# Casting DMAs of the wide layers' weights read from the copy in SBUF

### Which function is being tuned?

```python
def _cross_attention(q_in, kv_in, wq, bq, wk, bk, wv, bv, wo, bo, bias_k, bias_v):
    qh = (q_in @ wq + bq).reshape(b, q_len, H, K)      # H, K = 16, 128
    kh = (kv_in @ wk + bk).reshape(b, t, H, K)
    vh = (kv_in @ wv + bv).reshape(b, t, H, K)
    ...                                                # one learned key and value more
    weights = jax.nn.softmax(jnp.einsum('bqhk,bthk->bhqt', qh, kh) / scale, axis=-1)
    ctx = jnp.einsum('bhqt,bthk->bqhk', weights, vh).reshape(b, q_len, H * K)
    return ctx @ wo + bo
# twice: x = x + _cross_attention(layer_norm(x), xf, ...)
```

### Which lines change?

The casting DMA of each of the 16 groups takes its source from the group's slot of `qkv_full` in SBUF, and GpSimd waits for that copy's load ahead of the issue. Sizes, slots, and the waits of the other engines stay.

```diff
@@ def load_high(self, pool, g, qk_done, v_done):
         if g >= self.QKV_RING:
             pool.wait_ge(qk_done, 2 * (g - self.QKV_RING + 1))
             pool.wait_ge(v_done, g - self.QKV_RING + 1)
-        pool.dma_start(self.qkv[g % self.QKV_RING][:, 0], self.qkv_dram[g]
+        pool.wait_ge(self.qkv_in[g % 2], 16 * (g // 2 + 1))
+        pool.dma_start(self.qkv[g % self.QKV_RING][:, 0], self.qkv_full[:, g % 2]
                        ).then_inc(self.high_in[g % self.QKV_RING], 16)
```

### What does the profiler show before the change?

One profiled execution on the slowest core, in us unless ns is written; L12 is line 12 of the kernel. 1 busy time (PEld: TensorE's weight loads), 2 busy tenths in 40 slices (PEclk: granted clock), 3 DMA queues, 4 the chain that ended last, 5 costly groups with the idle time before them and its releaser, 6 DMA issues. The chain is left out here.

```text
span 347.4 us, 6319 instructions; the slowest of 8 cores (339.5 to 347.4 us)
## 1 busy us (share of the span) xinstructions
PE 292.8 (84%) x2212; PEld 255.5 (74%) x2212; DVE 199.1 (57%) x544; ACT 190.7 (55%) x516; POOL 132.2 (38%) x187
## 2 busy tenths in 40 slices
PE   0777888869899999779788999999979897988756
PEld 0665766538799999768487999999868665765445
DVE  0389889454787676663448776677540123679330
ACT  7389888523565665453545665556553232487252
POOL 7173970021746662596247256661500200100000
PEclk9999999977999999998999999999999969999969
DMA  7996050034699999627325555600300000600000
GB/s 182 325 272 193 21 164 1 2 66 147 185 286 329 325 280 309 241 93 221 112 66 179 182 164 171 215 30 2 121 0 2 0 0 0 245 0 2 2 0 15
DMA packets 10512, 44.72 MB, mean 129 GB/s; under 512 B 1137, under 2 KB 2161, under 8 KB 9202
## 3 DMA queue, kind: packets, MB, share of 16 engines
q1 hardware_dynamic: 7618, 29.91, 28.2%
q0 software_dynamic: 2448, 13.63, 12.1%
q10 hardware_dynamic: 416, 0.79, 1.0%
HBM read 44.19 MB, written 0.13 MB: 128 GB/s over the span
## 5 line engine op out<-in xcount | busy, mean ns | idle before, releaser
L1611 ACT ACTIVATE wide_psS<-wide_psS,wide_nmax 128x257 f32<-128x257 f32 x64 | 28.5, 445 | 53.1 <-DVE wide_nmax L1665 53.1
L1331 POOL TENSOR_TENSOR wide_qkv<-wide_qkv_full,wide_qkv 128x768 fp32r<-128x768 f32 x22 | 40.0, 1841 | 3.2 <-DMA wide_qkv<-in_qkv 3.0
L1436 POOL TENSOR_TENSOR wide_v<-wide_v_full,wide_v 128x512 fp32r<-128x512 f32 x16 | 20.5, 1284 | 52.6 <-ACT wide_v L1605 52.6
L931 ACT ACTIVATE gqa_Sm<-gqa_Sm,gqa_nmax 128x256 f32<-128x256 f32 x64 | 31.9, 502 | 3.9 <-DVE gqa_nmax L1047 3.8
L1523 PE MATMUL wide_psS<-wide_qk 128*128 128x258 f32 x192 | 30.8, 294 | 3.2 <-issue 2.7
L1556 PE MATMUL wide_psO<-wide_wo,wide_ctxT 128*128 128x256 f32 x128 | 31.5, 391 | 0.0
L1546 PE MATMUL wide_psC<-wide_PT,wide_v 128*128 128x256 f32 x192 | 31.3, 299 | 0.0
L1665 DVE TENSOR_REDUCE wide_nmax<-wide_psS 128x1 f32<-128x257 f32 x64 | 24.2, 419 | 10.7 <-PE wide_psS L1523 10.7
L1648 DVE SCALAR_TENSOR_TENSOR wide_qk<-wide_psQ,first_a,wide_qk 128x512 fp32r<-128x512 f32 x32 | 23.9, 746 | 10.5 <-ACT wide_qk L1598 10.5
L1523 PEld LDWEIGHTS wide_psS<-wide_qk 128*128 128x128 f32 x192 | 26.0, 189 | 4.5 <-issue 3.1
L1598 ACT ACTIVATE wide_qk<-wide_psQ,first_a 128x512 fp32r<-128x512 f32 x32 | 22.1, 689 | 12.2 <-PE wide_psQ L1486 11.8
(11 more groups left out here) (248 smaller groups left out, 695.1 us busy)
## 6 DMA issues: line engine op xcount, KB each, us to landing
wide_qkv_full<-in_qkv SPq DMA_DIRECT2D x16, 768.0 KB, 6.0
wide_qkv<-in_qkv POOLq DMA_DIRECT2D x11, 768.0 KB, 6.9
wide_wo<-in_wo SPq DMA_DIRECT2D x16, 256.0 KB, 5.6
wide_qkv_last<-in_qkv POOLq DMA_DIRECT2D x5, 768.0 KB, 7.6
value_rows<-in_bv SPq DMA_DIRECT2D x2, 1024.0 KB, 12.2
learned_value_rows<-in_bias_v SPq DMA_DIRECT2D x2, 1024.0 KB, 16.6
mlp_w<-in_w_fc SPq DMA_DIRECT2D x2, 1024.0 KB, 13.0
mlp_w<-in_mlp_w SPq DMA_DIRECT2D x2, 1024.0 KB, 8.2
```

The source lines that it names most:

```text
L931: nc.scalar.activation(Sm[:, n % SM, at], Sm[:, n % SM, at], ACT.Exp, bias=nmax[:, n % SM, g:g + 1], scale=-1.0, accum_out=place_of_sum).t ...
L1331: pool.tensor_tensor(self.qkv[g % self.QKV_RING][:, 1, piece], self.qkv_full[:, g % 2, piece], self.qkv[g % self.QKV_RING][:, 0, piece].bi ...
L1611: nc.scalar.activation(psS[:, n % RING, 0:KS], psS[:, n % RING, 0:KS], ACT.Exp, bias=nmax[:, n % 4:n % 4 + 1], accum_out=sums[:, h % 2, qt ...
```

### What were the times without the change?

| | us |
|---|---|
| median of 3 runs | 351.29 |
| the three runs | 349.25, 351.29, 366.89 |
| the profiled execution, its own time | 349.36 |
| its span, slowest core (2) | 347.4 |
| spans of all cores | 339.5 to 347.4 |
| PE / DVE / ACT / POOL busy in the span | 292.8 / 199.1 / 190.7 / 132.2 |
| stretch of wide layer 1 and of wide layer 2, about | 73 to 168 and 168 to 255 |

### What was expected?

TensorE was taken as the bound in the wide layers. Two late groups at 1.5 us, one at 2 us and one at 2.5 to 5 us, less 2 us paid before, gave 6 us and 357 us, range 349.5 to 364.

### Faster or slower?

Slower: a run takes 0.97% more time than it did.

| | before | with the change |
|---|---|---|
| median of 15 runs, us | 349.76 | 352.59 |
| lowest run, us | 347.48 | 351.12 |
| ratio to before, 95% interval | | 1.0097 (1.0068 to 1.0127) |
| span of the profiled execution, slowest core, us | 347.4 | 350.3 |
| read from DRAM, MB | 44.19 | 31.61 |

The kernel is 1.0% slower, some 3.4 us (0.97% of 349.76). A few executions of a kernel are some per cent slower for a lower granted clock on one half of the chip, whatever the kernel; every ratio here leaves them out, and the medians of times don't, which is part of why the two medians lie only 2.8 us apart.

What follows compares the result with a forecast made beforehand.

Steps and rivals of the forecast that it cites:

- GpSimd has 1.0 us of slack: Wide layers: TensorE works without a gap, 9.7 us a pair; GpSimd's delivery of low halves has 1.0 us to spare.
- the first late copy: Layer 1, first group whose full copy lands late: the slack was to take the delay.
- No work goes, an order is added: Casting DMAs: DRAM reads fall by 12.6 of 44 MB, bytes into SBUF stay; each high half must await its copy.
- The loop is the landing plus 4.2 us: Load, issue, subtraction, next load: binds above 5.5 us landing; layer 2 hides, layer 1 takes 11.2 us and more.
- The size: Late groups from 95 to 145 us, summed: 6 us more, of 3 to 11, for 357 us.
- the old 2 us wait: TensorE's 2.03 us wait before the change, after a late high half; counted as already paid.
- the group behind the MLP weights: Layer 1, copy loaded behind the MLP weights: 2.5 to 5 us, of which 2 us were paid before.
- The two groups put at 1.5 us each: Layer 1, behind the first late group: two loops of 11.2 us, costing 1.5 us each.
- The group put at 2 us: Layer 1, one late group with somewhat more traffic ahead of its copy: 2 us.
- The other side: Busy stretch bound by DRAM, not DMA engines: copies land in 5.3 us, old wait goes, 348 us; no separate chance given.

### Why the mechanism was right and its size was not

The main cause: with the change GpSimd issues each casting DMA only when the full copy has landed, ahead of the subtraction that TensorE needs, and that copy's load is itself started by the subtraction before. In layer 1, where other weights are loaded beside, this loop takes 10.9 to 12.6 us from issue to issue, against 9.7 us for TensorE's pair of heads. On the slowest core GpSimd waits 15.4 us for copies (none before) and TensorE 4.7 us for subtractions (2.0 before); by the mean of the 8 cores TensorE waits 2.2 us (0.5 before), layer 1 takes 94.8 us (92.6 before), and the kernel is 1.0% slower. The runs that show it: with the wait alone and the DRAM source it took 1.7% longer than before (0.4 to 2.9%); with a third slot for the copies, which cuts the loop, the changed kernel took 0.9972 of the time before; with the other loads moved away, which shortens it, 1.0003. With the third slot and the DRAM source it took 0.9985, so the source isn't the cause.

**TensorE is the bound in the wide layers, GpSimd has 1.0 us of slack.** Right of the bound. The slack isn't the same everywhere: with the change the first late copy held GpSimd up by 3.0 us and TensorE didn't wait, since in the kernel before that group's subtraction had ended 3.2 us before TensorE took it (98.96 against 102.19). Of the four late groups behind it TensorE waited for three.

**No work goes, an order is added.** Right. The DRAM reads fell from 44.2 to 31.6 MB and the time rose.

**The loop is the landing plus 4.2 us and binds above a landing of 5.5 us, so in layer 1 and not in layer 2.** Right as to the layers, and in part by luck. The loop was 0.5 to 0.6 us longer than this sum: with a landing of 6.2 us it took 11.1 us, not 10.4, since that much passes between the landing and the issue. So it binds above a landing of about 4.9 us (an estimate: 9.7 less 4.8), and with the 5.3 us that the forecast took over from before it would by this sum have bound in layer 2 as well. It didn't, because with the change the copies landed there in 4.2 to 4.5 us. TensorE waited for no subtraction in layer 2; in layer 1 they took 6.1 to 7.8 us and it waited three times.

**The size: +6 us net of the old 2 us wait, of 3 to 11, and 357 us.** This is the step that failed: +3.4 us was measured. The term that was mis-sized is the group behind the MLP weights, put at 2.5 to 5 us from the slowest landing of before, 10.8 us. That landing was the load issued at 98.99, behind the value rows; the one behind the MLP weights, issued at 130.43, took 10.5 us. Neither number held in the new order. The same two loads landed in 7.8 and 6.1 us, and TensorE waited 0.93 us for the group behind the MLP weights. With the wait alone and the DRAM source they landed in 8.0 and 8.8 us, and TensorE waited 3.54 us for that group, within the 2.5 to 5 us of the forecast. So the new order with its later loads takes 1.7 to 2.8 us off the landings of before, and the SBUF source the rest, 2.7 us of it at the load behind the MLP weights (one execution of each, on its slowest core). Why the order does so is not shown; the loads were 11 us apart and not 9.7, so more of the weights queued before may have drained. The other terms were off too, both ways. The two groups put at 1.5 us each cost 2.58 us of wait and, for the next, no wait but 1.7 us of slower products: the granted clock fell to a mean of 0.73 in the 5 us after that wait. The group put at 2 us, for somewhat more traffic ahead of its copy, cost 1.14 us. By the last late group TensorE had lost 4.8 us on the kernel before: its first product on that group came 6.14 us later (149.22 against 143.08), and 1.35 us of this was there before the first loop. The forecast had 6.

Of these 4.8 us only 2.8 were left at the end of layer 1 in the profiled executions (97.9 against 95.2 us). On the slowest core the kernel before had its own low clock there, and the changed one had not. The windows of before, then those of after (length in us, busy us of TensorE, its weight loads, VectorE, ScalarE and GpSimd with instructions in brackets, granted clock, DMA share, GB/s):

```profile
155.00:160.00 5.00, 3.12 (x18) 2.98 (x19) 1.71 (x5) 1.91 (x6) 4.98 (x6) 0.84 0.66 210
160.00:165.00 5.00, 5.00 (x26) 4.34 (x24) 1.39 (x3) 1.06 (x2) 2.15 (x2) 0.82 0.97 271
```

```profile
155.00:160.00 5.00, 5.00 (x39) 4.76 (x38) 4.21 (x11) 3.04 (x9) 4.98 (x3) 1.00 0.09 36
160.00:165.00 5.00, 2.33 (x19) 2.04 (x18) 1.33 (x3) 1.13 (x5) 4.13 (x5) 1.00 0.55 182
```

The change isn't shown to do this. From 155 to 170 us a 5 us window with a clock of 0.84 or less stands on 6 of the 8 cores before and on 5 of the 8 with the change, so it falls on a core by chance, as far as one execution of each can tell. By the mean of the 8 cores layer 1 grew by 2.2 us (92.6 to 94.8), 1.6 us of it TensorE's waits for subtractions.

Part of the miss in the 357 us is the base and not the change: the 6 us were added to 351.29 us, the median of 3 executions. Over 15 the kernel before took 349.76 us, 1.5 us less.

**The other side: the busy stretch is bound by DRAM, the copies land in 5.3 us there too, and the time is 348 us.** It didn't come, but it wasn't empty. On the slowest cores the busiest windows of 5 us moved up to 345 GB/s before and up to 389 GB/s with the SBUF source, on any core from 95 to 140 us up to 381 and 419, and the high halves issued from 70 to 240 us landed in 3.8 us by the median instead of 6.4. The Trainium skill states in "DMA: Bandwidth & Descriptors", section "Where 436 GB/s comes from", that transfers from HBM are held to about 358 GB/s a core and transfers within SBUF to 435. The order of the two fits. The first limit doesn't: before, all weights came from DRAM, and the cores 0 and 6 had windows of 5 us with 374 to 381 GB/s, so the measured number decides. The relief went to the high halves, whose landing no longer mattered, and the copies, on which the loop hangs, still took 6.1 to 7.8 us.

**The source itself.** The forecast gave it no cost. The runs agree: where the copies are there in time, the SBUF and the DRAM source with three slots took 0.9972 and 0.9985 of the time before, and 92.5 and 92.4 us in layer 1 by the mean of the 8 cores.

### What carries over to other kernels?

A transfer that takes its source from another transfer's target saves DRAM reads, but it puts two landing times in a row and moves a wait into the issuing engine's program; ask what stands behind that wait, and whether what it waits for is started by what it holds up. Compare the length of such a loop (landing, issue, work, next issue) with the period of the engine that bounds the kernel, in the stretch where the DMA engines are fullest: here 11 against 9.7 us cost 1%, and another slot or fewer loads beside made it vanish. A landing time read from a trace holds for the order in which it was measured: the same 768 KB landed in 3.6 us when issued 4.3 us ahead of the next load with nothing else beside, and in 8 us and more when issued with it, which cost 8%. A landing isn't the whole of its link in a loop either: here 0.5 to 0.6 us more passed before the DMA that waited for it was issued. And the other cores of a profile are worth a look before a difference of the slowest one is put down to the kernel.

### What did the runs show of the hardware?

A casting DMA of 768 KB from SBUF to SBUF landed in 3.6 us in quiet stretches, where the same from DRAM took 4.6 to 5.4 us; reading from SBUF while all engines worked on it showed no cost (layer 1 of 92.5 us against 92.4 with three slots, by the mean of the 8 cores).

One wait of 2.58 us on TensorE was followed by a mean granted clock of 0.73 over 5 us, a wait of 2.03 us in the kernel before by a clock of 1.00, and so were waits of 1.54 and 1.67 us on another core of the changed kernel. The first cost 1.7 us more than itself. The window behind the 2.03 us wait (columns as above):

```profile
145.00:150.00 5.00, 5.00 (x45) 5.00 (x44) 3.68 (x9) 4.35 (x11) 3.44 (x2) 1.00 0.48 193
```

And the single-head stage, the same in all kernels here, took 19.1 us on the slowest core of two profiled executions and 16.1 in six. In the first of them, the kernel before, the granted clock was 0.70 and 0.78 from 275 to 288 us. It is a matter of the core and not of the kernel: the other seven cores of that execution took 16.1 us, and so did seven of the changed kernel's, whose eighth, not its slowest, took 19.1. So 3 us between two profiles can be the clock in a stage that no change touched, which is as much as this change costs; stage times tell more than spans.
